# A three-stage kernel: half of a small product moved from TensorE to VectorE in the last stage, statistics taken in pairs, and the setup's loads and stores reordered

**Trace summary.** The page is one execution under the profiler, slowest core; times in us unless marked ns, Lnnn a source line. Parts: engine busy times, 40 slices in busy tenths (PEclk is TensorE's granted clock), DMA queues, the critical chain, the costliest instruction groups (busy, mean ns, idle before and its releaser), DMA issues. The chain is left out here.

```text
span 1889.7 us, 76961 instructions
## 1 busy us (share of the span) xinstructions
PE 1803.5 (95%) x25670; PEld 1551.5 (82%) x25701; DVE 1518.0 (80%) x4601; ACT 1239.2 (66%) x2918; POOL 834.8 (44%) x850
## 2 busy tenths in 40 slices
PE   8399999999999999999999999999597999999998
PEld 7299999999999999999999999999493777777776
DVE  5488888888888888888888888888568888888887
ACT  1377777777777777777777777777153666666665
POOL 1033322333223332333223332233056999999997
PEclk9999999999999999999999999999787999999999
DMA  4200000000000000000000000000210000000000
GB/s 95 82 9 8 8 8 8 8 8 8 8 8 8 8 8 8 8 8 8 8 8 8 8 8 8 8 8 7 61 46 22 0 0 0 0 0 0 0 0 34
DMA packets 50049, 25.51 MB, mean 13 GB/s; under 512 B 24553, under 2 KB 47988, under 8 KB 49652
## 3 DMA queue, kind: packets, MB, share of 16 engines
q1 hardware_dynamic: 47831, 24.26, 5.9%
q10 hardware_dynamic: 1972, 0.86, 0.2%
q0 software_dynamic: 224, 0.11, 0.0%
HBM read 16.23 MB, written 8.93 MB: 13 GB/s over the span
## 5 line engine op out<-in xcount | busy, mean ns | idle before, releaser
L654 POOL TENSOR_TENSOR y0lo<-y_whole,y0hi 125x384 f16<-125x384 f32 x410 | 376.1, 917 | 905.4 <-ACT y_whole L612 905.4
L616 ACT ACTIVATE z1hi<-ps 128x375 f16<-128x375 f32 x820 | 397.7, 485 | 343.8 <-PE ps L555 343.8
L679 DVE TENSOR_TENSOR z1lo<-ps,z1hi 128x375 f16<-128x375 f32 x820 | 449.7, 548 | 194.8 <-ACT z1hi L616 194.8
L554 PE MATMUL ps<-ATlo,y0hi 125*128 125x150 f16 x2460 | 585.7, 238 | 0.0
L553 PE MATMUL ps<-AThi,y0hi 125*128 125x150 f16 x2460 | 567.9, 242 | 3.3 <-POOL y0lo L654 3.3
L555 PE MATMUL ps<-AThi,y0lo 125*128 125x150 f16 x2460 | 565.5, 239 | 0.0
L684 DVE TENSOR_TENSOR y<-ps,negb 125x384 f32<-125x384 f32 x820 | 450.8, 550 | 29.7 <-PE ps L570 0.7
L568 PE MATMUL ps<-W1hi,z1hi 128*128 128x128 f16 x2460 | 459.4, 221 | 0.2 <-DVE y L684 0.2
L570 PE MATMUL ps<-W1hi,z1lo 128*128 128x128 f16 x2460 | 453.9, 219 | 0.0
L569 PE MATMUL ps<-W1lo,z1hi 128*128 128x128 f16 x2460 | 453.6, 219 | 0.0
L608 ACT ACTIVATE y0hi<-ps 125x384 f16<-125x384 f32 x820 | 405.8, 495 | 21.4 <-PE ps L533 21.4
(11 more groups left out here) (196 smaller groups left out, 2343.1 us busy)
## 6 DMA issues: line engine op xcount, KB each, us to landing
z_static<-z_rows SPq DMA_DIRECT2D x1640, 4.4 KB
pooled_rows<-stage SPq DMA_DIRECT2D x820, 2.5 KB
xs<-in_x_v SPq DMA_DIRECT2D x5, 720.7 KB, 12.5
z_rows<-zp SPq DMA_DIRECT2D x15, 234.4 KB
parts<-pooled_rows SPq DMA_DIRECT2D x8, 256.0 KB, 6.3
h_rows<-h SPq DMA_DIRECT2D x16, 96.0 KB, 1.8
h2r<-h_rows SPq DMA_DIRECT2D x6, 256.0 KB, 2.6
out<-h2r SPq DMA_DIRECT2D x6, 256.0 KB, 2.1
```

The costliest lines, as they stand in the source:

```text
L554: nc.tensor.matmul(o, hi, alo, start=False, stop=False, skip_group_check=True)
L616: nc.scalar.activation(z1hi[:, q, 0:GV], ps[:, Z1B + q % 2, 0:GV], ACT.Identity).then_inc(z1hi_done, 1)
L654: nc.gpsimd.tensor_tensor(y0lo[0:R, par, q, :], y0f[0:R, q, :], y0hi[0:R, par, q, :], ALU.subtract).then_inc(y0lo_by_pool, 1)
L679: nc.vector.tensor_tensor(z1lo[:, q, 0:GV], ps[:, Z1B + q % 2, 0:GV], z1hi[:, q, 0:GV], ALU.subtract).then_inc(z1lo_done, 1)
```

**Timings so far.**

- median of 3 runs: 1889.93 us (1888.03 to 1891.75)
- profiled execution: 1891.53 us, span 1889.7 us
- PE, DVE, ACT, POOL busy, whole span: 1803.5, 1518.0, 1239.2, 834.8 us
- stretch 0 to 63 us (setup): PE, DVE, ACT, POOL busy: 43.07, 33.42, 18.93, 6.48 us
- stretch 63 to 80 us (end of setup, start of the token stage): 0.00, 5.35, 0.00, 0.00 us
- stretch 80 to 1380 us (token stage): 1272.23, 1046.45, 909.30, 382.18 us
- stretch 1480 to 1870 us (last stage, 162 steps): 388.51, 341.17, 255.19, 368.23 us
- granted TensorE clock, 1430 to 1440 us, 1440 to 1450 us, 1480 to 1870 us: 0.50, 0.54, 1.00

**Reference program.**

```python
    def _layer(x, A, W, b, g, be, m, v, relu):          # x: 64 x 64 x 75 x 3, A: 75 x 75
        x = jnp.einsum('btvc,co->btvo', x, W)
        x = jnp.einsum('uv,btvo->btuo', A, x)
        x = x + b
        x = (x - m) * (g * jax.lax.rsqrt(v + EPS)) + be
        if relu:
            x = jax.nn.relu(x)
        return x
...
    def step(h, _):                                     # 30 times
        h = h + 0.01 * jnp.tanh(h)
        h = h * jax.nn.sigmoid(h)
        h = _layernorm(h, ln_w, ln_b)
        h = jnp.einsum('bsc,dc->bsd', h, W) + b
        return (h, None)
    x, _ = jax.lax.scan(step, x, None, length=N_ITERS)
    return x
h = _L0_tok_ref(x, ...)                                 # three layers, 3 -> 128 -> 128 -> 64, mean over 75
h = jnp.concatenate([h, txt], axis=1)
h = h + _L0_attn_ref(_layernorm(h, axis=-1), ...)
h = h + _L0_ffn_ref(_layernorm(h, axis=-1), ...)
```

**Change tried.** Last stage: every second chunk's addition of 0.01 tanh is one VectorE instruction on PSUM in place of TensorE's product. A statistics instruction reads two rows of 64 interleaved, so that its two halves (of even and odd elements) are the two rows; the operations that joined the halves of one row go, and with them GpSimd's addition. The normalisation follows the statistics as before by two steps, but statistics, roots, normalisation and transposition of a chunk come one step earlier than before: in steps 1, 1, 3 and 3 after its tanh in place of 2, 2, 4 and 4.

Setup: x slabs 2 to 4 are requested after the small constants have landed; maxima and constants are taken in another order; the high parts of slabs 0 to 3 no longer wait for all products; the stores of z are split over SyncE's and GpSimd's queues; the first two groups are fetched inside the setup. A group's eight fetches become four, each writing two copies of its rows.

```diff
+def fetch(eng, zs, zst, zst_loaded, it, par):
+    src = zs[:, :, :, bass.ds(it, 1)].rearrange("q w c one e -> q (w c) (one e)")
+    for q in range(QUART):
+        eng.dma_start(zst[32 * q:32 * q + 4 * CIN, par, 0:GV],
+                      src[q].rearrange("(one r) e -> one r e", one=1).to_broadcast([2, 2 * CIN, GV])).then_inc(zst_loaded[par], 16)
...
@@ setup @@
+            def store_z(eng, stored, k, firsts, rest):
+
+                f0, even, units = k * ZF, ZF - 1, slice(k * QUART, (k + 1) * QUART)
+                eng.wait_ge(zhi_done, k + 1)
+                eng.wait_ge(zlo_done, k + 1)
+                for c in firsts:
+                    eng.dma_start(zs[:, :, c, f0:f0 + even].rearrange("q w f e -> f q w e"),
+                                  zp[c * ZF:c * ZF + even, units]).then_inc(stored, 16)
+                if rest:
+                    eng.dma_start(zs[:, :, :, f0 + even].rearrange("q w c e -> c q w e"),
+                                  zp[even:ZP:ZF, units]).then_inc(stored, 16)
@@ setup, sync @@
                 for k in range(ZK):
+                    if k == 2:
+                        sp.wait_ge(loaded, NPAR * 16)
                     sp.dma_start(xs[:, k, :], x_v[:, k]).then_inc(x_loaded[k], 16)
+                sp.wait_ge(zst_clear, 1)
                 for k in range(ZK):
-                    sp.wait_ge(zhi_done, k + 1)
-                    sp.wait_ge(zlo_done, k + 1)
...
-                    for c in range(CIN):
-                        sp.dma_start(zs[:, :, c, f0:f0 + even].rearrange("q w f e -> f q w e"),
-                                     zp[c * ZF:c * ZF + even, units]).then_inc(z_stored[k], 16)
-                    sp.dma_start(zs[:, :, :, f0 + even].rearrange("q w c e -> c q w e"),
-                                 zp[even:ZP:ZF, units]).then_inc(z_stored[k], 16)
+                    store_z(sp, z_stored[k][0], k, (0, 1), False)
+                    if k < 2:
+                        for stored in z_stored[0]:
+                            sp.wait_ge(stored, ZSTORES * 16)
+                        fetch(sp, zs, zst, zst_loaded, k, k)
@@ setup, gpsimd @@
                 pool.partition_all_reduce(mxa[:], mx[:], P, RMAX).then_inc(max_all, 1)
+                for k in range(ZK):
+                    store_z(pool, z_stored[k][1], k, (2,), True)
@@ setup, scalar @@
-                roots()
-                for n in range(ZN):
-                    z_whole(n)
-                act.wait_ge(zf_done, ZN)
+                for n in range(2):
+                    z_whole(n)
+                roots()
+                for n in range(2, 3 * QUART):
+                    z_whole(n)
                 act.wait_ge(sz_ready, 1)
                 z_high(0)
...
+                z_high(2)
+                for k in range(3, ZK):
+                    for n in range(k * QUART, (k + 1) * QUART):
+                        z_whole(n)
                     z_high(k)
...
@@ tokenise, sync @@
-                sp.wait_ge(z_stored[0], ZSTORES * 16)
-                fetch(0, 0)
-                fetch(1, 1)
...
@@ feed_forward, gpsimd @@
-                    nc.gpsimd.tensor_tensor(var[:, b, :], s2[:, b, :], q2[:, b, :], ALU.add).then_inc(added, 1)
-                    pool.wait_ge(added, n + 1)
                     nc.gpsimd.tensor_tensor(rs[:, b, :], var[:, b, :], expo[:], ALU.pow).then_inc(rs_done, 1)
@@ feed_forward, tensor @@
...
+                    if on(0) and c % 2 == 0:
+                        pe.wait_ge(th_done, s + 1)
+                        nc.tensor.matmul(ps[:, c, :], pct[:], th[:, c % 2, :], start=False, stop=True,
+                                         skip_group_check=True).then_inc(y_ready[0], 1)
-                    if on(4):
+                    if on(3):
...
-                    if on(0):
-                        pe.wait_ge(th_done, s + 1)
-                        nc.tensor.matmul(ps[:, c, :], pct[:], th[:, c % 2, :], start=False, stop=True,
-                                         skip_group_check=True).then_inc(y_ready, 1)
@@ feed_forward, vector @@
-                for r in range(CR):
-                    last = v_.bn_stats(bs[:, b, r, :], g_[:, cn % NG, r, :])
...
+                for j in range(CP):
+                    last = v_.bn_stats(pairs[:, b, j, :], src[:, 2 * j:2 * j + 2, :].rearrange("p i d -> p d i"))
+                last.then_inc(bns, 1)
+                dve.wait_ge(bns, n + 1)
+                v_.tensor_scalar(var[:, b, :], squares(pairs, b), D * EPS, None, ALU.add).then_inc(made, 1)
...
+                    if on(0) and c % 2 == 1:
+                        dve.wait_ge(th_done, s + 1)
+                        v_.scalar_tensor_tensor(ps[:, c, :], th[:, c % 2, :], 0.01, ps[:, c, :],
+                                                ALU.mult, ALU.add).then_inc(y_ready[1], 1)
```

More of the change, by code:

```diff
@@ L100, in build, with setup @@
         ident = sb("ident", [P, P])
-        z_stored = [sem(f"z_stored{k}") for k in range(ZK)]
+        zst = sb("z_static", [P, 2, GV + 4], F16)
+        z_stored = [(sem(f"z_stored_by_sync{k}"), sem(f"z_stored_by_pool{k}")) for k in range(ZK)]
+        zst_loaded = [sem(f"z_static_loaded{i}") for i in range(2)]
         with nc.sbuf_tensor("zp", [P, ZN, 2, GV], F16) as zp:
-            setup(nc, ps, x_v, AT, A, W0T, W1, W2, par01, par1, par2, zs, zp, z_stored,
+            setup(nc, ps, x_v, AT, A, W0T, W1, W2, par01, par1, par2, zs, zp, zst, z_stored, zst_loaded,
                   AThi, ATlo, abar, W0K, W1hi, W1lo, negb1, W2s, b2row, ident)
-            tokenise(nc, ps, zs, z_stored, pooled_dram, AThi, ATlo, abar, W0K, W1hi, W1lo, negb1)
+            tokenise(nc, ps, zs, zst, z_stored, zst_loaded, pooled_dram, AThi, ATlo, abar, W0K, W1hi, W1lo, negb1)
         fuse(nc, ps, pooled_dram, h2_dram, txt, weights, W2s, b2row, ident, out)
-ZSTORES = CIN + 1
-def setup(nc, ps, x_v, AT, A, W0T, W1, W2, par01, par1, par2, zs, zp, z_stored,
+ZSTORES = 2
+def fetch(eng, zs, zst, zst_loaded, it, par):
[3 more added lines that the diff above has]
+                      src[q].rearrange("(one r) e -> one r e", one=1).to_broadcast([2, 2 * CIN, GV])).then_inc(zst_loaded[par], 16)
+def setup(nc, ps, x_v, AT, A, W0T, W1, W2, par01, par1, par2, zs, zp, zst, z_stored, zst_loaded,
           AThi, ATlo, abar, W0K, W1hi, W1lo, negb1, W2s, b2row, ident):
@@ L160, in setup @@
         band_clear = sem("band_clear")
+        zst_clear = sem("z_static_clear")
         at_loaded = sem("at_loaded")
@@ L226, in roots @@
                     nc.scalar.activation(r2[:, 1, :], r2[:, 0, :], ACT.Sqrt).then_inc(root_ready, 1)
-                roots()
-                for n in range(ZN):
-                    z_whole(n)
-                act.wait_ge(zf_done, ZN)
-                act.wait_ge(sz_ready, 1)
                 def z_high(k):
+                    act.wait_ge(zf_done, (k + 1) * QUART)
                     nc.scalar.activation(slab(zp, k)[:, :, 0, :], slab(zf, k), ACT.Identity,
                                          scale=sz[0:ZP, :]).then_inc(zhi_done, 1)
+                for n in range(2):
[3 more added lines that the diff above has]
+                    z_whole(n)
+                act.wait_ge(sz_ready, 1)
                 z_high(0)
@@ L242, in _ @@
                 nc.scalar.activation(W1hi[:], w1[:], ACT.Identity, scale=sc[:, 7:8]).then_inc(hi_made, 1)
-                for k in range(2, ZK):
+                z_high(2)
+                for k in range(3, ZK):
+                    for n in range(k * QUART, (k + 1) * QUART):
+                        z_whole(n)
                     z_high(k)
@@ L260, in _ @@
                 pool.memset(W0K[:], 0.0).then_inc(pool_filled, 1)
+                pool.memset(zst[:], 1.0).then_inc(zst_clear, 1)
                 pool.wait_ge(max_ready, 1)
                 pool.partition_all_reduce(mxa[:], mx[:], P, RMAX).then_inc(max_all, 1)
+                for k in range(ZK):
+                    store_z(pool, z_stored[k][1], k, (2,), True)
             @block.vector
@@ L288, in _ @@
                 link(v_.memset(mx[:], 0.0))
-                for k in range(2):
-                    x_max(k)
+                x_max(0)
+                dve.wait_ge(at_loaded, 16)
+                link(v_.tensor_reduce(acol[:, 0:1], at[:], AX_X, ALU.add))
+                v_.tensor_scalar(acol[:, 1:2], acol[:, 0:1], 1.0 / V, None, ALU.mult).then_inc(abar_ready, 1)
                 dve.wait_ge(loaded, NPAR * 16)
@@ L295, in _ @@
                 v_.tensor_scalar(r2[:, 0, :], row2[:, 4, :], EPS, None, ALU.add).then_inc(var_ready, 1)
-                x_max(2)
+                x_max(1)
                 dve.wait_ge(root_ready, 3)
@@ L320, in _ @@
                           v_.tensor_reduce(mx[:, 4:5], w1[:], AX_X, ALU.max, apply_absolute_value=True)])
-                x_max(3)
-                dve.wait_ge(at_loaded, 16)
+                x_max(2)
                 dve.wait_ge(pool_filled, 4)
-                link(v_.tensor_reduce(acol[:, 0:1], at[:], AX_X, ALU.add))
```

(122 more changed lines are left out.)

19 lines of the change are left out of this document (1 added, 18 removed).

**Effect.** The kernel now needs 4.1% less time.

The changed kernel took 1812.87 us, the median of four runs (1811.73 to 1814.82). The kernel before took 1890.7 us beside it; the ratio is 0.9591, 95% interval 0.9575 to 0.9608. The span of the profiled execution fell from 1889.7 to 1813.0 us, by 76.7 us.

What follows compares the result with a forecast made beforehand. The prediction took gapless TensorE to bound the last stage, with three engines at 1.85 to 2.0 us a step after the change, and TensorE the token loop. 1890 - 66 (last stage) - 20 (setup) = 1804 us, range 1789 to 1827.

Steps and rivals of the forecast that it cites:

- the chain of waits: Last stage: gapless TensorE chain of 2.41 us a step falls to 1.98 us on average, 2.03 us expected; 66 us less.
- its sum: Whole kernel: 1890 us less 66 us in the last stage and 20 us in the setup gives 1804 us.
- give back enough to take the work over: Last stage: cheaper statistics save VectorE about 0.25 and 0.2 us, moved work adds 0.35 us; GpSimd loses the addition.
- 175 equal steps: Last stage: 0.38 us less in each of 175 steps, 66 us in all.
- the setup: Before the token stage: slabs 0 to 3 stored during the products, first matmul near 60 us, 20 us less.
- The other side: Last stage: waiting TensorE falls to half clock, steps of about 3.96 us, about 2150 us; chance of slower 0.03.
- its likeliest case: Whole kernel: 1804 us, within a range of 1789 to 1827 us; chance of faster 0.96.

**Why the prediction was right, and which terms were off.**

**The main cause.** The kernel became faster because one step of the last stage (one of the 180 passes of a chunk through it) fell from 2.407 to 2.004 us: 173 steps, 69.6 us. TensorE has no gap there before or after, and it lost every second of its 0.86 us products of tanh with 0.01, 0.43 us a step. With these products alone put back on TensorE, the step was 2.402 us again and the kernel took 1881.6 us. The prediction took this from the chain of waits, where four TensorE parts of 0.22, 0.89, 0.44 and 0.86 us followed each other without anything between, and expected 1.98 us at best and 2.03 us with waits. That part of its sum was right to 4 us in 66.

**The moved work fits only because the statistics became cheaper.** The prediction said that VectorE and GpSimd give back enough to take the work over, and put VectorE at about 2.0 us of work a step; it was 1.9 us (312.46 of 330 us at 2.004 us a step). The runs show that both halves are needed. The kernel just told, with cheaper statistics but every product on TensorE, gained nothing in the step. With every second product off TensorE, but the old statistics, a step took 2.441 us and the kernel 1895.4 us, slower than before the change; the chain there ran through GpSimd's power and VectorE, which was busy for 268.33 of 280 us. Both of these kernels also had the new setup and fetches, worth about 16 us, which the kernel before had not, so in the last stage the second half alone cost time. With both halves and the shorter lags, but the old setup and fetches, the kernel went from 1889.7 to 1829.0 us.

**Left out of the sum: the fill of the last stage.** The fill is the time in which the six chunks enter one after the other. The prediction counted 175 equal steps and gave nothing for it. From the first to the seventh tanh the changed kernel took 32.4 us, the kernel before 20.7 us: 11.7 us given back. The changed kernel's timeline shows one round of it:

```profile
1431.55 0.59 ACT L1281 ACTIVATE g<-ps 128x512 f32<-128x512 f32 x1
...
1432.17 0.88 DVE L1327 BATCH_NORM_STATS2 bn_pairs<-g 128x6 f32<-128x128 f32 x4 [3.29 <-ACT g L1281]
...
1433.20 0.88 DVE L1327 BATCH_NORM_STATS2 bn_pairs<-h2r 128x6 f32<-128x128 f32 x4
...
1434.79 0.68 DVE L1350 SCALAR_TENSOR_TENSOR x<-x_centred,rs 128x512 f32<-128x512 f32 x1
...
1435.53 2.08 PE L1296 MATMUL ps<-x,ident 128*128 128x512 f32 x2 [1.75 <-DVE x L1350]
1437.65 0.60 ACT L1275 ACTIVATE th<-ps 128x512 f32<-128x512 f32 x1 [5.50 <-PE ps L1296]
1438.14 0.59 ACT L1281 ACTIVATE g<-ps 128x512 f32<-128x512 f32 x1
```

VectorE makes the start value of the next chunk (x) after the statistics of the last one in its order. These now belong to the chunk one step back, whose SiLU (g) ScalarE makes only after the tanh of the newest chunk. So each start waits for a whole trip from one start to the next: 6.6 to 7.3 us in three of the rounds. Before the change the statistics lay two steps back, and the first three rounds took 4.5 us each, filled mostly by TensorE's two products at half clock:

```profile
1440.47 0.60 ACT L1270 ACTIVATE th<-ps 128x512 f32<-128x512 f32 x1 [3.87 <-PE ps L1291]
...
1441.12 2.07 PE L1313 MATMUL ps<-th,pct 128*128 128x512 f32 x2 [0.69 <-ACT th L1270]
...
1442.99 1.91 PE L1291 MATMUL ps<-x,ident 128*128 128x512 f32 x2
...
1444.94 0.60 ACT L1270 ACTIVATE th<-ps 128x512 f32<-128x512 f32 x1 [3.38 <-PE ps L1291]
```

That it is the order, and not the moved addition, two runs show. With all additions back on TensorE the fill still took 30.8 us. With the six start values made ahead of the first step, on VectorE and GpSimd, it took 22.4 us, and the kernel 1803.55 us, 9.3 us under the changed one. That it is the lag shortened by one step that made this order costly is read from these lines; no run put the old lag back.

**Sized too large: the setup.** The prediction expected the token stage's first matmul near 60 us and 20 us gained. It came at 63.06 us, and of these 17.7 us only 13.3 were left at the first mixing product, the one with A (71.20 us), and 12.6 at the start of the attention. Three things were not in the sum. SyncE's last stores stood behind the two fetches in its queue, so that its issues ended at 59.87 us although the data were ready at 54.31 us. GpSimd, which now issues a part of the stores, closes its setup with a DRAIN of 7.32 us (6.32 to 9.05 us in the five traces in which it stores, about 1.2 us in the two in which it does not), and the token stage could only begin at its end, 62.78 us. With GpSimd's last two stores moved to ScalarE, the first matmul came 0.5 us after SyncE's last issue in place of 3.2 us, but SyncE's six issues took 1.3 us longer, and the kernel took 1812.09 us, the same as the changed one within the spread of the runs. And GpSimd's first subtraction came at 70.24 us, 5.7 us after its operand; in the kernel before that came only 1.4 us after it (82.16 to 83.57 us). In all seven traces of this case GpSimd's first operation of the token stage began 7.1 to 7.9 us after VectorE's first one there, whatever had gone before. The kernel before spent most of this time waiting for its fetch, so the late start was nearly hidden; the change took the fetch away and made it visible.

The attention, whose code is the same, took between 55.8 and 59.7 us from the start of GpSimd's first operation to that of its last in the seven traces. The kernel before took 59.7 us and the one with only the last stage changed 56.0 us, with the same code up to there, so the 2.4 us by which the changed kernel's trace (57.3 us) was shorter are no gain of the change.

**The other side did not come.** The prediction's rival was TensorE at half clock throughout the last stage. The granted clock was 1.00, the level of 2.4 GHz, from 1450 to 1780 us; TensorE never stood still there for more than 0.22 us. In the last stage only the fill, after 8 us in which TensorE did nothing (1409.6 to 1417.8 us), ran mostly at the lower level of 1.2 GHz: 0.55 on average from 1415 to 1450 us. The Trainium skill, "TensorE: Matmul & The Clock Gate", section "Part 1: The HAM clock gate", says that the lower clock is the default and activity releases it; these stretches agree.

**The sum.** 69.6 us from the steady steps, 16.1 up to the first tanh and 2.6 behind the last, less 11.7 in the fill, make the 76.6 us between the two spans. The prediction had 66 for the steps and 20 for the setup, and nothing else. Against it the steps gave 3.6 us more, the end 2.6 us more, the time up to the first tanh 3.9 us less, and the fill took 11.7 us; that is why the time lies 9 us above its likeliest case. That the miss is no larger is in part luck: 2.6 us at the end were not in the sum, and 2.4 of the 16.1 us are the attention's.

**What to carry to other kernels.**

Where one engine has no gap, work taken from it pays in full only as far as the engine that takes the work over has room: free that room in the same change, and test each half alone. Count the fill of a software pipeline by itself: a shorter lag left the step at 2.402 us where TensorE set the pace, and in the fill it can tie the start of one chunk to the SiLU of the one before, here for 11.7 us. A setup that ends earlier exposes what had been hidden behind its last wait, so look at every engine's last record of the one stage and its first instruction of the next, not only at the one that was waited for.

**What the runs showed of the hardware that was not expected.**

GpSimd's first operation in the token stage starts 7.1 to 7.9 us after the stage begins, in seven of seven traces, with its operand ready up to 6.5 us earlier (65.15 and 71.66 us in the kernel that makes all start values first) and no instruction shown in between. It is not the last two of its stores: with these moved to ScalarE, so that GpSimd's last issue ended 11 us before the stage began, it was 7.5 us. Entering a new block is not enough either: in the last stage's block of the changed kernel GpSimd's first operation starts with VectorE's (1413.66 and 1413.70 us), and its first power 0.15 us after its operand (1414.78 to 1414.93 us). What all seven traces have here, and none at the start of the two later blocks, is a pair of MODIFY_POOL_CONFIG at the line of the late subtraction, which is also the first TENSOR_TENSOR of the whole program on GpSimd. In the changed kernel the pair starts at 63.10 and 63.13 us:

```profile
L674 POOLq MODIFY_POOL_CONFIG  x2: 11/11/11, 63.1 to 63.1; - x2
```

From its end to the subtraction it is 7.1 us here and up to 7.8 us in the others. The time runs from the pair and not from the operand: in the two kernels with the old setup the operand came late, and the subtraction 1.1 and 1.4 us after it, but 7.4 and 7.5 us after the pair. Whether the pair is the cause stays open; no run here took it away. The Trainium skill, "GPSIMD Engine Reference", section "2.1 Instruction dispatch", says that the first call of a freshly loaded kernel of GpSimd pays about 6 us with no visible instruction, measured behind a MODIFY_POOL_CONFIG. These traces agree in kind, with 7.1 to 7.8 us behind the pair, but no run here shows that a load happened.

GpSimd's spans in the profile can't be added up one by one. These are its lines in the last stage of the kernel before:

```profile
1649.91 0.70 POOL L1239 TENSOR_TENSOR var<-s,q 128x8 f32<-128x8 f32 x1
1650.69 1.64 POOL L1241 TENSOR_TENSOR rs<-var,expo 128x8 f32<-128x8 f32 x1
1652.29 0.20 POOL L1239 TENSOR_TENSOR var<-s,q 128x8 f32<-128x8 f32 x1
1652.57 1.98 POOL L1241 TENSOR_TENSOR rs<-var,expo 128x8 f32<-128x8 f32 x1
```

The same addition takes 0.70 and 0.20 us, the same power 1.64 and 1.98 us, and the pairs start 2.38 us apart, close to the step. The Trainium skill, "Perfetto Trace Analysis", section "GPSIMD Engine Instruction", advises timing GpSimd by the distance of starts rather than by spans; these rows agree.
